# Attention exponents in two-head banks, value products as steps of their own, new instruction orders, and a reordered start

## The edit

Three things are changed.

- Exponents: for the first two key blocks a ring bank holds two heads by 256 queries (or 128), in place of one head by 512 (or 384). One masked product covers both heads' diagonals, and banks without a diagonal get none. The number of banks and of score products stays. The fourth block's exponents lie beside the second's in `pr`.
- The value products become steps p0 to p7, with places of their own in the orders; the copies of their sums follow p3 and p7.
- The start: the row numbers are worked out for the first pair first, its gather is issued before eight of the nine areas are cleared, the experts' weights (w1, w3, w2) are loaded when that gather has landed, and ScalarE and VectorE wait for the other constants at their first use. ScalarE runs a one-element Square first.

All order lists (fill, loop, drain, and the readers of every engine) and the lists of banks are new.

```diff
-        ORDER = ("x0 x1 b38 a32 m0 g1 a33 b39 m1 b5 c0 m2 m3 c1 b40 m4 g2 c2 x2 x3 m5 d1 d2 m6 x4 g3 m18 x5 m19 d3 "
-            "c3 g4 a34 c4 a35 g7 m7 c5 b41 m8 b6 b7 b8 x6 d4 b9 m11 b10 g8 b11 c6 b12 m9 d5 b13 m10 m12 b42 "
-            "c7 b14 g9 b15 b16 b17 d6 x7 b18 c8 b19 g5 b20 d7 d8 b21 a36 c9 e0 b43 g18 m13 e1 m14 g17 g6 b22 "
-            "f0 c10 d9 e2 g10 m15 c11 d10 e7 d11 c22 b23 e8 g19 c23 a37 q0 g11 g12 b24 a38 b25 b26 m16 g13 "
-            "e11 g14 g15 e12 b27 q1 q2 g16 q3 b28 e3 b29 b30 e4 h0 b31 q4 m17").split()
+        ORDER = ("x0 x1 x2 b38 m0 g1 a32 b39 m1 b5 a33 c0 a34 c1 f0 g2 m2 c2 m3 m4 x3 b40 d1 x4 d2 m5 x5 b41 g3 c3 "
+            "m6 d3 m18 m19 c4 g4 a35 g7 m7 c5 m8 b6 b7 a36 b8 x6 d4 b9 c6 b10 m11 a37 b11 m9 d5 b12 m10 b13 "
+            "b42 g8 b14 b15 c7 b16 a38 m12 g9 b17 d6 b18 g5 b19 c8 m13 g18 b20 g17 x7 d7 d8 m14 b21 c9 e0 b43 "
+            "g6 e1 b22 g10 c10 d9 g19 e2 c11 d10 g11 d11 c22 g12 b23 c23 q0 g13 b24 e7 p0 m15 b25 g14 g15 m16 "
+            "e8 q1 g16 b26 p1 p2 e11 e12 p3 b27 q2 q3 b28 p4 e3 b29 b30 p5 m17 p6 e4 p7 q4 h0").split()
...
-        EXPS = [(f"b{23 + NT * b + t}", b, t, h, m) for b in range(2) for t in range(NT)
-                for m in [(1, 1, 2, 4)[t]] for h in range(0, NH, m)]
+        EXPS = [(f"b{23 + NT * b + t}", b, t, h, m, q, w) for b in range(2) for t in range(NT)
+                for m in [4 if t == 3 else 2] for h in range(0, NH, m)
+                for q, w in [((0, 256), (256, 256)), ((0, 256), (256, 128)), ((0, 256),), ((0, 128),)][t]]
...
-                              (wk, "wk"), (wv, "wv"), (wo, "wo"), (ropeq, "ropeq"), (ropek, "ropek"), (rw, "rw"),
-                              (w1, "w1"), (w3, "w3"), (w2, "w2")):
+                              (wk, "wk"), (wv, "wv"), (wo, "wo"), (ropeq, "ropeq"), (ropek, "ropek"), (rw, "rw")):
...
+            sp.wait_ge(s["x0"], full("x0", 0))
+            for dst, name in ((w1, "w1"), (w3, "w3"), (w2, "w2")):
+                sp.dma_start(dst[:, :, :], a[name]).then_inc(experts_in, 16)
...
+                    for u, (_, b, t, h, m, q, w) in [x for x in enumerate(EXPS) if x[1][0] == step]:
+                        if u >= 3:
+                            pe.wait_ge(s["pexp"], upto("pexp", n, u - 2))
+                        for x in range(0, m, 2):
+                            last = mm(ering[u % 3][:, x * w:(x + 2) * w], ks[:, b * NKV + (h + x) // 2, t * P:(t + 1) * P],
+                                      qs[:, b * NH + h + x:b * NH + h + x + 2, t * P + q:t * P + q + w], start=x == 0,
+                                      stop=False, skip_group_check=True)
+                        if q == 0:
+                            ends = ering[u % 3][:, 0:m * w].rearrange("p (h w) -> p h w", w=w)[:, :, 0:P]
+                            last = mm(ends, identb[:, :], maskb[:, P:2 * P].unsqueeze(1).to_broadcast([P, m, P]),
+                                      start=False, skip_group_check=True)
+                        last.then_inc(s["pe_st"], 1)
+                if c == "p":
+                    if k == 0:
                         for name, value in before(step, 7, n):
                             pe.wait_ge(s[name], value)
-                    for u, (_, b, t, h, m) in [x for x in enumerate(EXPS) if x[1][0] == step]:
...
-                    if k > 23:
-                        pv(n, k - 24)
-                if step == "b31":
-                    pv(n, 7)
+                    pv(n, k)
...
-            act.wait_ge(loaded, 16 * LOADS)
+            act.wait_ge(cleared, 1)
+            act.activation(warm[:, :], half3[:, 0:1], ACT.Square).then_inc(warmed, 1)
...
-            presets = 0
-            for ap, v in ((qs[96:P, :, :], 0.0), (ks[96:P, :, :], 0.0), (va[:, :, :, :], 0.0), (wT[:, :, :], 0.0),
-                          (wdec[:, :], 1.0), (mext[:, 0:1], 0.0), (half3[:, :], 1.5),
-                          (ks[96:96 + PIECES, :, :], 1.0), (va[:, :, :, HD:HD + 1], 1.0)):
-                presets += 1
-                pool.memset(ap, v).then_inc(cleared, 1)
-                pool.wait_ge(cleared, presets)
-            pool.wait_ge(rows, ROW_STEPS)
+            pool.memset(half3[:, :], 1.5).then_inc(cleared, 1)
+            pool.wait_ge(cleared, 1)
...
+                    if not later(n):
+                        clear()
```

More of the change, by code:

```diff
@@ L21 @@
 NEG = -1.0e30
-LOADS = 24
+LOADS = 21
+LATE_LOADS = 3
 CASTS = 6
-ROW_STEPS = 6
+ROW_STEPS = 6 * 2
 PIECES = 3
@@ L95, in tower @@
         hw = sb("hw", [P, T])
+        warm = sb("warm", [P, 1])
         pad = sb("pad", [P, 1])
@@ L152, in tower @@
         maskf = mn[:, 1, 0:2 * P]
-        self32 = ab[:, 0, 0:NE * D]
+        self32 = ab[:, 1, 0:NE * D]
         psum = ctx.enter_context(nc.psum_tensor("psum", [P, 8, T], f32))
@@ L162, in tower @@
         mscr = dram("mscr", [PIECES, 2 * NH, T], bf16)
-        SKEW = dict(f=0, g=1, m=2, q=2, b=3, a=4, e=4, h=4, x=5, c=5, d=5)
-        ORDER = ("x0 x1 b38 a32 m0 g1 a33 b39 m1 b5 c0 m2 m3 c1 b40 m4 g2 c2 x2 x3 m5 d1 d2 m6 x4 g3 m18 x5 m19 d3 "
[3 rows of a table removed]
-            "e11 g14 g15 e12 b27 q1 q2 g16 q3 b28 e3 b29 b30 e4 h0 b31 q4 m17").split()
[L180 to L185, removed]
+        SKEW = dict(f=0, g=1, m=2, q=2, b=3, p=3, a=4, e=4, h=4, x=5, c=5, d=5)
+        ORDER = ("x0 x1 x2 b38 m0 g1 a32 b39 m1 b5 a33 c0 a34 c1 f0 g2 m2 c2 m3 m4 x3 b40 d1 x4 d2 m5 x5 b41 g3 c3 "
[3 rows of a table added]
+            "e8 q1 g16 b26 p1 p2 e11 e12 p3 b27 q2 q3 b28 p4 e3 b29 b30 p5 m17 p6 e4 p7 q4 h0").split()
+        READ_ACT = ("b38 m0 m1 b39 g1 b5 c0 b40 b41 c1 a34 c2 c3 g4 c4 g7 m7 m8 c5 a36 m11 m10 c6 m12 g8 g9 c7 g5 g18 "
+            "c8 g17 c9 e0 b22 m15 e1 c10 g10 e7 g19 c22 b23 b24 g12 q0 b25 g14 b26 b27 p3 b28 b29 b30 e3 p7 "
+            "h0").split()
+        READ_DVE = ("g1 x0 x1 x2 a32 a33 g2 c0 c1 m2 m3 c2 m4 x3 m5 x4 c3 m6 m18 m19 x5 c4 a35 c5 b6 b8 b9 x6 a37 b10 "
+            "b11 c6 m9 m12 b12 b13 m13 b14 b16 b17 b18 m14 c7 b19 c8 x7 b20 b21 b43 m15 c9 g6 m16 c10 e2 c11 "
+            "e8 m17 g11 g13 e11 q1 c23 g15 e12 g16 e4 q2 q3").split()
         READ_POOL = ("b38 b39 b40 b41 g2 g3 m5 f0 b42 a37 a38 m13 m14 m16 g15 g16 q2 m17 q4").split()
@@ L213, in tower @@
                 4: [("c0", f"c{NCH - 1}")], 5: [("c0", f"c{NCH - 1}"), ("b23", "b30")],
-                7: [("c0", "c22"), ("b24", "b31")]}
+                7: [("c0", "c22"), ("p0", "p7")]}
         def taken(bank, at):
@@ L230, in tower @@
                     b6=[(0, "smax", len(MAXIMA)), (1, "smax", len(MAXIMA))],
-                    b23=[(0, "pexp", len(EXPS)), (1, "pexp", len(EXPS)), (5, "pexp", len(EXPS))], b24=[(7, "yT", 2)])
+                    b23=[(0, "pexp", len(EXPS)), (1, "pexp", len(EXPS)), (5, "pexp", len(EXPS))], p0=[(7, "yT", 2)])
         USERS = [[] for _ in range(8)]
@@ L284, in tower @@
         TAIL = dict(
-            PE=("x0.11 x1.11 a32.12 m0.14 a33.12 m1.14 b5.13 c0.11 m2.14 c1.11 m4.14 c2.11 x2.11 x3.11 d1.11 d2.11 "
[19 rows of a table removed]
-            ACT=("b38.13 m0.14 m1.14 b39.13 b5.13 b40.13 c0.11 g1.15 c1.11 b41.13 c2.11 c3.11 g4.15 a34.12 c4.11 g7.15 "
[10 rows of a table removed]
-            DVE=("g1.15 x0.11 x1.11 a32.12 a33.12 c0.11 m2.14 g2.15 c1.11 m3.14 m4.14 m5.14 x2.11 c2.11 x3.11 x4.11 "
[14 rows of a table removed]
+            PE=("x0.11 x1.11 x2.11 m0.14 a32.12 m1.14 b5.13 a33.12 c0.11 a34.12 c1.11 m2.14 c2.11 m4.14 x3.11 d1.11 "
[21 rows of a table added]
+            ACT=("b38.13 m0.14 m1.14 b39.13 g1.15 b5.13 c0.11 b40.13 b41.13 c1.11 a34.12 c2.11 c3.11 g4.15 c4.11 g7.15 "
[10 rows of a table added]
+            DVE=("g1.15 x0.11 x1.11 x2.11 a32.12 a33.12 g2.15 c0.11 c1.11 m2.14 m3.14 c2.11 m4.14 x3.11 m5.14 x4.11 "
[14 rows of a table added]
             POOL=("b38.13 b39.13 b40.13 b41.13 g2.15 g3.15 m5.14 b42.13 a37.12 a38.12 m13.14 m14.14 m16.14 g15.15 "
@@ L335, in tower @@
         )
-        FILL_BANKS = ("063420625062176412715763754765204247601523474406234633157105326060172435660424322663423047354016"
-            "0610610666666610610612234626")
-        TAIL_BANKS = ("014567016016016016016666666660162346234601456701601601616166666606234234601460601616660623601466"
-            "01616660236016016663")
+        FILL_BANKS = ("030463731047533264261027341477504110543462753551462340247521136057243765225365446464105645157601"
+            "6001061061666263203246464646")
+        TAIL_BANKS = ("014567016016016016016666666660162346234601456701601601606166666606234234601460161606660623601461"
+            "61606660236014160663")
         FILL, TAIL = [{engine: [(x.split(".")[0], int(x.split(".")[1])) for x in text.split()]
@@ L364, in tower @@
         idx_in = ctx.enter_context(nc.semaphore("idx_in"))
-        rows = ctx.enter_context(nc.semaphore("rows"))
+        rowed = ctx.enter_context(nc.semaphore("rows"))
+        experts_in = ctx.enter_context(nc.semaphore("experts_in"))
+        warmed = ctx.enter_context(nc.semaphore("warmed"))
```

(107 more changed lines are left out.)

## The computation

```python
h = _L0_tok_ref(x, L0_tok_ple_table, 3, 64)              # gather of 64 columns
h = h + _L0_attn_ref(_layernorm(h, axis=-1), ...)        # gated recurrence over 512 tokens
h = h + _L0_ffn_ref(_layernorm(h, axis=-1), ...)         # the part below
# inside _L0_ffn_ref: 4 heads of 16, 2 key/value heads
scores = jnp.einsum('bhtd,bhsd->bhts', q, k) / jnp.sqrt(jnp.float32(HD))
scores = jnp.where(causal[None, None], scores, jnp.float32(-1e+30))
att = jax.nn.softmax(scores, axis=-1)
y = jnp.einsum('bhts,bhsd->bhtd', att, v).transpose(0, 2, 1, 3).reshape(Bx, Tx, Cx)
...
for e in range(NE):                                      # 8 experts, top 2 weighted
    hh = jax.nn.silu(flat @ w1[e].T) * (flat @ w3[e].T)
    out = out + weights[:, e:e + 1] * (hh @ w2[e].T)
```

## Where the time went without the edit

| what | value |
|---|---|
| median of 3 runs | 1479.11 us |
| profiled execution, its own time | 1479.69 us |
| span of that profile | 1477.8 us |
| PE busy | 1320.9 us, 89% |
| DVE busy | 1106.1 us, 75% |
| ACT busy | 762.3 us, 52% |
| POOL busy | 655.3 us, 44% |
| chain that ended last | PE 58%, DVE 20%, issue 8%, ACT 5% |

### Profiler output for the unedited kernel

One profiled execution on the slowest core, in us unless ns is written; L12 is line 12 of the kernel. 1 busy time (PEld: TensorE's weight loads), 2 busy tenths in 40 slices (PEclk: granted clock), 3 DMA queues, 4 the chain that ended last, 5 costly groups with the idle time before them and its releaser, 6 DMA issues.

```text
span 1477.8 us, 25659 instructions
## 1 busy us (share of the span) xinstructions
PE 1320.9 (89%) x8082; PEld 599.4 (41%) x8144; DVE 1106.1 (75%) x2348; ACT 762.3 (52%) x1191; POOL 655.3 (44%) x1245
## 2 busy tenths in 40 slices
PE   0556879999999999999999999999999999999988
PEld 0324344434344444444353444444443534333322
DVE  2446677887888788888878888888888787747444
ACT  0332637374655646473746556464737465453432
POOL 5467547636363644536363636445363433321000
PEclk9657979999999999999999999999999999999989
DMA  5003021202030201202030202011020202020000
GB/s 126 8 8 55 4 47 27 38 9 57 10 55 1 59 5 34 28 19 44 8 55 8 55 1 58 5 34 28 19 44 8 50 9 49 10 49 9 1 8 8
DMA packets 39908, 42.58 MB, mean 29 GB/s; under 512 B 23040, under 2 KB 33664, under 8 KB 38272
## 3 DMA queue, kind: packets, MB, share of 16 engines
q1 hardware_dynamic: 35760, 37.71, 11.1%
q0 software_dynamic: 4096, 4.20, 3.6%
HBM read 27.87 MB, written 14.02 MB: 28 GB/s over the span
## 4 chain that ended last, share of the span: by engine, by line
PE 58%; DVE 20%; issue 8%; ACT 5%; POOL 2%; DVEq 1%; ACTq 0%; POOLq 0%
PE psum L552 55%; DVE hh L1289 4%; DVE nm L1164 3%; PE psum L558 2%; ACT pr L915 2%; DVE xg L1282 1%; PE psum L644 1%; POOL x L1327 1%; DVE st L1006 1%; DVE st L1004 1%; DVE dlt L1088 1%; DVE uT L1057 1%; DVE t L1159 1%; DVE mt L1105 1%; DVE mt L1129 1%
## 5 line engine op out<-in xcount | busy, mean ns | idle before, releaser
L1289 DVE TENSOR_TENSOR hh<-psum,sl 128x1024 f32<-128x1024 f32 x192 | 234.3, 1221 | 119.1 <-ACT sl L951 56.2
L951 ACT ACTIVATE sl<-psum 128x1024 f32<-128x1024 f32 x192 | 196.4, 1023 | 219.9 <-PE psum L552 206.0
L1164 DVE TENSOR_REDUCE nm<-psum 128x1 f32<-128x384 f32 (+3 forms) x352 | 210.5, 636 | 31.9 <-PE psum L552 31.1
L552 PE MATMUL psum<-xh,w 64*128 64x512 f32 x768 | 218.5, 642 | 9.2 <-DVE x L1190 5.7
L552 PE MATMUL psum<-xg,w 64*64 64x512 f32 (+1 forms) x1024 | 207.3, 617 | 4.9 <-DVE hh L1289 3.3
L915 ACT ACTIVATE pr<-psum 128x512 f32<-128x512 f32 (+1 forms) x352 | 171.8, 565 | 43.7 <-PE psum L552 42.4
L552 PE MATMUL psum<-hh,w 128*64 128x512 f32 x768 | 189.7, 601 | 0.0
L552 PE MATMUL psum<-maskb,identb 128*128 128x128 bf16 (+2 forms) x704 | 172.5, 245 | 9.2 <-issue 4.6
L1327 POOL DMA_INDIRECT x<-in_table,idxc x128 | 123.4, 964 | 41.9 <-issue 39.1
L552 PE MATMUL psum<-ks,qs 128*128 128x128 bf16 (+3 forms) x482 | 110.5, 301 | 9.8 <-DVE nm L1164 7.5
L552 PE MATMUL psum<-qs,ks 128*128 128x512 bf16 (+2 forms) x352 | 105.1, 346 | 14.5 <-ACT pr L915 8.1
(11 more groups left out here) (224 smaller groups left out, 2299.5 us busy)
## 6 DMA issues: line engine op xcount, KB each, us to landing
qs<-qscr SPq DMA_DIRECT2D x32, 256.0 KB
qscr<-qp SPq DMA_DIRECT2D x16, 384.0 KB, 2.5
qs<-qscr SPq DMA_DIRECT2D x32, 128.0 KB
out<-ot SPq DMA_DIRECT2D x32, 128.0 KB, 2.0
kscr<-kp SPq DMA_DIRECT2D x16, 192.0 KB, 2.7
ks<-kscr SPq DMA_DIRECT2D x16, 192.0 KB
x<-in_table,idxc POOLq DMA_INDIRECT x128, 3.4
ks<-kscr SPq DMA_DIRECT2D x16, 128.0 KB
```

The costliest lines, as they stand in the source:

```text
L552: return pe.matmul(out, lhsT, rhs, start=start, stop=stop, **k)
L951: act.activation(sl[:, u % 2, :, :], h1pair, ACT.Silu).then_inc(s["silu"], 1)
L1164: dve.tensor_reduce(out=nm[:, t, b * NH + h:b * NH + h + m], in_=sring[u % 2][:, 0:m * w].rearrange("p (h w) -> p h w", w=w), axis=AX, op= ...
L1289: tt(out=hh[:, k % 3, :, :], in0=h3pair, in1=sl[:, k % 2, :, :], op=ALU.mult).then_inc(s["hh"], 1)
```

## Timing with the edit

Change in run time: +1.1%.

The changed kernel takes 1494.72 us (median of 4 runs, 1494.06 to 1499.24) beside 1479.07 us of the kernel before: 1.0109 times the time, with an interval of 1.0095 to 1.0123. It is slower by 15.6 us. Its profiled execution was the longest of the four (1499.24 us, span 1497.4 us), so that profile shows 19.6 us more than the one before.

A forecast was written before the change was run, and what follows sets the result against it. TensorE was taken to bound the loop, and the dependency chain the time ahead of 300 us. Start 9, masked products 6 and waits 5 made 20 us off 1479, less 3 lost: 1462 us, with 1442 to 1477 eight times in ten.

The forecast's parts named there:

- TensorE bounds the loop at 97.93 busy of 100 us: Loop: TensorE is busy 97.93 of 100 us in a stretch, so only some 2% can be taken from waits.
- New orders put at zero: Fill and drain: new orders could not be costed, so put at zero, with an uncertainty of some 12 us.
- 3 us in all for waits that move: Loop or fill: 3 us of the summed gain expected to be lost to the next wait.
- The other side: New orders put a step ahead of a late reader: 2 us wait in ten iterations, 5 us in fill; 1486 us; slower 0.09.
- 5 us by waits for exponents and copied sums that vanish: Loop: waits for exponents (6.6 us) and copied sums (4.2 us) mostly vanish as value products stand apart; 5 us saved.
- 6 us by halving the masked products: Loop: 256 masked products of 128 columns become 128 of 256; 50 ns saved per pair, times 128, 6 us.
- 9 us by the start: Start: gather issued at about 5 us, clearing holds the Newton step until about 23 us; 9 us saved, mostly passed on.

## Afterwards

### Why the prediction was wrong

Forecast were 1462 us and a faster kernel; measured were 1494.72 us and a slower one. The main cause is the new order of the loop, on all engines' lists, with the PSUM banks that follow from it. With the order and bank lists of before put back, and everything else of the change kept, the kernel took 1474.33 us: the lists cost 20.4 us. They make TensorE ask for four PSUM banks before VectorE or ScalarE has read them (for the output sum, the state products, the copies of the states, and one more copy), and the iteration grew from 81.36 to 84.26 us; with the old lists it took 81.64.

- **That TensorE bounds the loop at 97.93 busy of 100 us** was right, and should have been read the other way round. It says that waits have 2% to give, and that waits which a new order adds are paid for: 3.6 us of new ones, less 0.5 us of an old one that went, made the iteration 2.9 us longer. After the change the same stretch is 94.32 busy.
- **New orders put at zero: this is the step that failed.** The forecast put the fill and the drain of the new orders at zero, and gave the loop's order no term but 3 us in all for waits that move; it took it for granted that this order would remove waits. In the loop it cost 2.9 us per iteration, some 29 us, while the drain became 8.0 us shorter. The other side was named, 2 us of wait in each of ten iterations and 5 us in the fill, 1486 us in all; it was given a chance of 0.09. Its size in the loop was near, its place was not: the waits are at a query product, the score products and two expert steps, none at a value product, and the first expert product came earlier, not later. What a new list does to a result can be read: VectorE's new list has the output sum behind one more step, a rotary product, and in the trace of before TensorE asked for that bank less than 2 us after the sum was done. The forecast used neither.
- **5 us by waits for exponents and copied sums that vanish: no.** In the profiles the waits for the exponents in the score products went from 6.6 us before 512-column products (and 1.5 us before 384-column ones) to 5.9 and 7.7 us; with the old orders and the new banks they were 5.5 us between 400 and 1000 us, 1.9 before. The 4.2 us for the copied sums were not in the loop at all: they are three waits in the drain before, of up to 1.5 us each, the first at 1227.8 us. After the change those are gone, and the same transposes wait 3.2 us for other results. A bank of three still waits for the exponents of the one three places earlier.
- **6 us by halving the masked products: no.** With one head per bank put back into the changed kernel the period was 84.15 us, and 84.26 with two. The estimate of 50 ns saved per pair was taken from means that hold a pipeline's latency. The spacing of starts would have told it. TensorE's timeline before (start us, us):

```profile
638.68 0.22 PE L552 MATMUL psum<-maskb,identb 128*128 128x128 bf16 x1
638.74 0.33 PE L552 MATMUL psum<-qs,ks 128*128 128x384 bf16 x1
```

and after:

```profile
645.46 0.27 PE L564 MATMUL psum<-maskb,identb 128*128 128x256 bf16 x1
645.57 0.49 PE L564 MATMUL psum<-qs,ks 128*128 128x256 bf16 x2
```

  The next product starts 0.06 us after a mask of 128 columns and 0.11 us after one of 256: two small ones cost 0.12 us, one large 0.11, so 128 pairs save about 1 us at most in the whole kernel. The Trainium skill, page "TensorE: Matmul & The Clock Gate", section "Step-by-step: what each phase is for", gives 55.6 ns for back-to-back products of 128 columns, of which 2.3 ns are not columns; the 0.06 us here agree.
- **9 us by the start: right in kind, 7 in size.** The first gather is issued 6.6 us earlier (4.99 in place of 11.56 us), the first Newton step 7.4 us (25.08 in place of 32.52), and the first expert product 6.9 us (4.5 to 9.9 us in the profiles of the six other kernels that start so). The Newton step was expected at 23 us; it comes at 25.08 because GpSimd's clearing ends at 24.65, and because one of VectorE's small steps ahead of it took 1.57 us while GpSimd cleared, in place of 0.17.
- **Why the longest wait, for the output sum, is what it is.** VectorE's small products with two inputs in SBUF took 0.23 us alone and 1.17 and 1.19 us while GpSimd ran one of its three products of 1.27 us. The new order of ScalarE released GpSimd earlier, into the middle of that chain. With ScalarE's old place for the gate exponents the products took 0.23 us again and the wait of 1.48 us was gone. But it was not worth 1.48 us: the period fell by 0.5 us only, because GpSimd's products then stretched two later operations of the same chain. And with the output sum moved ahead of the router's products the wait vanished too, but three products were stretched in place of two and the period rose to 84.5 us. The Trainium skill, page "SBUF — State Buffer", section "Who interferes with whom", says that a VectorE instruction with two SBUF inputs contends with a GpSimd instruction that reads SBUF, and that a `tensor_reduce` never does on this chip; the trace agrees, with the reductions at 0.21 to 0.22 us throughout. Products with one input in PSUM took 0.68 us while GpSimd ran, as at other times.
- **What three small edits give back.** With the gate exponents later on ScalarE, the state products earlier on VectorE and one step in another bank, TensorE's order unchanged, the kernel took 1480.79 us, 13.9 us less than the changed kernel, and the iteration 82.3 us. So most of the loss lay in where two readers stood in their lists and in one bank, not in TensorE's own order. The rest of the 20.4 us was not traced to a single edit.

### What to carry to other kernels

Where an engine is 98% busy in a loop, a new order has little to win and much to lose: for each step that is moved, look up when its inputs and its PSUM bank come free in the old trace, and count each tight place as a loss until shown otherwise. A wait that disappears is worth its length only if the engine that caused it has slack behind it; here VectorE worked on through a chain, and the wait moved to the next results. Merging small products into large ones saves what the spacing of their starts shows, not the difference of their mean durations.

### What the runs showed of the hardware that was not expected

VectorE's small products and copies in SBUF are not slowed in proportion by GpSimd but held to the end of the GpSimd instruction that runs, to within 0.1 us: 128x64 products of 0.23 us took up to 1.35 us, and a copy of 7 columns took 1.25 us in place of 0.17. So the start of three GpSimd products, moved by a microsecond, decides which VectorE instructions are hit.

TensorE's clock fell to half in the middle of the loop in the profiles of the changed kernel, and of three others that keep TensorE's new order; in the profile of before, and in that with the old orders, it held 2.4 GHz from about 230 us until past 1300 us. In the changed kernel such a fall lasted 3.4 us from 1036 us on, in an iteration of 86.9 us in place of 84.3; the granted clock of the stretch around it (busy time by stretch, the clock is the third number from the end) is 0.89:

```profile
1030.00:1045.00 15.00, 13.93 (x88) 7.63 (x85) 11.85 (x27) 2.89 (x5) 6.50 (x18) 0.89 0.06 5
```

The fall is not all of that iteration. Once in the loop GpSimd pauses between two gathers, 4.72 us here, at about the same place in every profile. Its next operations then meet VectorE's chain and hold two small operations of 0.17 us for 0.84 and 0.51 us, and TensorE waits 0.62 us for a row maximum behind them, 2.2 us ahead of the fall:

```profile
1022.72 0.95 POOL L1354 DMA_INDIRECT x<-in_table,idxc  x1 [4.72 <-issue]
...
1031.20 1.27 POOL L1417 TENSOR_TENSOR hy<-h,y 128x512 f32<-128x512 f32 x1
...
1031.67 0.84 DVE L1225 TENSOR_SCALAR bt<-bt 128x8 f32<-128x8 f32 x1
1032.54 0.51 DVE L475 TENSOR_SCALAR bt<-bt 128x8 int32<-128x8 int32 x1
...
1033.80 0.34 PE L564 MATMUL psum<-ks,qs 128*128 128x384 bf16 x1 [0.62 <-DVE nm L1183]
```

In the kernel before the pause is 5.54 us long, and its iteration no longer than the others (81.4 us). In the four profiles with a fall at this place TensorE had such a wait of 0.6 to 1.7 us there. In two further profiles with TensorE's new order (the output sum ahead, and the gate exponents later) it had none as long, and the clock did not fall between 310 and 1440 us. But waits of 1.48 us passed without a fall in most iterations, so what sets off a single fall stays open. The times of the changed kernel also spread more (1494.06 to 1499.24 us, against 1478.74 to 1481.16 in all runs of the kernel before).
